# Second layer of a two-layer network: the experts' units taken in pairs through two joined PSUM banks, with rows loaded and outputs stored through ScalarE's queue

**Profiler page.** One profiled execution on the slowest core, in us unless ns is written; L12 is line 12 of the kernel. 1 busy time (PEld: TensorE's weight loads), 2 busy tenths in 40 slices (PEclk: granted clock), 3 DMA queues, 4 the chain that ended last, 5 costly groups with the idle time before them and its releaser, 6 DMA issues. The chain is left out here.

```text
span 1193.9 us, 12805 instructions
## 1 busy us (share of the span) xinstructions
PE 854.5 (72%) x3620; PEld 408.9 (34%) x3620; DVE 926.5 (78%) x1285; ACT 641.9 (54%) x904; POOL 603.7 (51%) x358
## 2 busy tenths in 40 slices
PE   3767788779887765857867868867768868854654
PEld 1123233233342323333444444444435435411211
DVE  2567887877978556897768978978768967989896
ACT  0022312123122523685786997997787887972430
POOL 1021122031112672375657755567757858579986
PEclk9759989788897977689878989989979978975655
DMA  4887757757370264767766766667876777656661
GB/s 124 209 176 168 179 157 160 192 155 164 91 183 10 73 169 107 165 156 180 194 203 178 208 201 156 176 194 177 208 205 162 183 208 176 225 133 129 132 145 31
DMA packets 102850, 192.31 MB, mean 161 GB/s; under 512 B 13147, under 2 KB 68124, under 8 KB 90364
## 3 DMA queue, kind: packets, MB, share of 16 engines
q1 hardware_dynamic: 91516, 183.07, 59.0%
q0 software_dynamic: 11264, 8.43, 4.2%
HBM read 146.80 MB, written 32.06 MB: 150 GB/s over the span
## 5 line engine op out<-in xcount | busy, mean ns | idle before, releaser
L1671 POOL TENSOR_TENSOR hs<-hs,c_rep 128x1024 f32<-128x1024 f32 x123 | 302.9, 2462 | 178.6 <-DVE hs L1913 178.5
L1904 DVE TENSOR_TENSOR p_s_du<-p_s_du,b_rep 128x512 f32<-128x512 f32 x256 | 175.0, 684 | 58.2 <-PE p_s_du L2019 57.9
L2019 PE MATMUL p_s_du<-block_in,spread 96*128 96x512 bf16 x256 | 112.4, 442 | 110.2 <-DVE hs L1913 109.9
L1913 DVE TENSOR_TENSOR_SCAN hs<-decays,p_s_du 128x512 f32<-128x512 f32 x132 | 161.1, 1220 | 13.2
L1913 DVE TENSOR_TENSOR_SCAN hs<-slots,p_s_du 128x512 f32<-128x512 f32 x100 | 122.0, 1220 | 13.1 <-ACT slots L1810 3.4
L1706 POOL DMA_INDIRECT y_xr<-moe_sums,position x64 | 108.5, 1695 | 16.8 <-issue 9.0
L802 DVE TENSOR_TENSOR value_prod<-p_eb_y_acc,v 128x512 f32<-128x512 f32 x128 | 83.7, 683 | 42.3 <-PE p_eb_y_acc L1109 39.9
L2053 PE MATMUL p_a_g<-xgt,wm 128*128 128x256 f32 x192 | 61.4, 449 | 67.1 <-ACT xgt L1816 57.9
L1810 ACT ACTIVATE decays<-decays,a_neg 128x512 f32<-128x512 f32 x132 | 92.3, 715 | 26.7 <-DMA decays<-dt_rows 20.1
L2019 PEld LDWEIGHTS p_s_du<-block_in,spread 96*128 96x128 bf16 x256 | 26.1, 102 | 221.8 <-DVE hs L1913 190.1
L513 POOL TENSOR_TENSOR sc<-ex,ex_part 128x1024 f32<-128x1024 f32 x8 | 17.0, 2128 | 166.7 <-ACT ex_part L619 166.7
(11 more groups left out here) (193 smaller groups left out, 1690.2 us busy)
## 6 DMA issues: line engine op xcount, KB each, us to landing
decays<-dt_rows SPq DMA_DIRECT2D x33, 1024.0 KB
qb<-rq_rows SPq DMA_DIRECT2D x32, 1024.0 KB, 13.2
slots<-dt_rows SPq DMA_DIRECT2D x25, 1024.0 KB
wm<-in_wmoe SPq DMA_DIRECT2D x48, 384.0 KB, 13.7
moe_rows<-zeros SPq DMA_DIRECT2D x8, 774.0 KB, 6.2
xg<-moe_rows SPq DMA_DIRECT2D x48, 129.0 KB, 13.4
stack<-ex_part SPq DMA_DIRECT2D x96, 64.0 KB
block_in<-y_part SPq DMA_DIRECT2D x192, 32.0 KB
```

What stands on the lines that cost most here:

```text
L1671: nc.gpsimd.tensor_tensor(hs[:, n:n + 2], hs[:, n:n + 2], c_rep[p][:].unsqueeze(1).to_broadcast([128, 2, T]), ALU.mult)\
L1904: nc.vector.tensor_tensor(p_du[:, k % 2], p_du[:, k % 2], b_rep[p][:], ALU.mult).then_inc(dbu_done.sem, 1)
L1913: nc.vector.tensor_tensor_scan(hs[:, n % NA], home(8 * (b - 1) + k // 4)[:, bass.ts(j, T)], p_du[:, k % 2], 0.0, ALU.mult, ALU.add).then_i ...
L2019: nc.tensor.matmul(p_du[:, k % 2], spread[:, i], block_in[:, (2 * b + s) % NB, j], start=True, stop=True).then_inc(du_full.sem, 1)
```

**Timings so far.**

| | before |
|---|---|
| median of 3 runs | 1196.74 us (1195.35 to 1203.39) |
| the profiled execution's own time | 1195.64 us |
| its span in the trace | 1193.9 us |
| TensorE busy | 854.5 us (72%) |
| VectorE busy | 926.5 us (78%) |
| ScalarE busy | 641.9 us (54%) |
| GpSimd busy | 603.7 us (51%) |
| TensorE's mean granted clock | 0.832 of full speed |

**Reference program.**

```python
def step(hst, inp):                       # mixer: 256 channels x 16 states, over 512 tokens
    dt_t, B_t, C_t, u_t = inp
    dA = jnp.exp(dt_t[..., None] * A)
    dBu = dt_t[..., None] * B_t[:, None, :] * u_t[..., None]
    hst = dA * hst + dBu
    y = jnp.einsum('bdn,bn->bd', hst, C_t)
    return (hst, y)
...
gates = jax.nn.sigmoid(xf @ Wg)           # 8 experts, the best 2 of each token, and one shared
vals, idx = jax.lax.top_k(gates, TOP_K)
vals = vals / vals.sum(axis=-1, keepdims=True)
w = jnp.zeros((T, E), x.dtype).at[jnp.arange(T)[:, None], idx].add(vals)
shared = jax.nn.silu(xf @ Ws1) * (xf @ Ws3) @ Ws2
h = jax.nn.silu(jnp.einsum('td,edf->tef', xf, We1)) * jnp.einsum('td,edf->tef', xf, We3)
routed = jnp.einsum('tef,efd,te->td', h, We2, w)
out = (shared + routed) / (N_SHARED + TOP_K)
```

**Patch.** Two tiles of a group form one pair, and a pair is one unit: 12 pairs in a group, the last with one tile, since a group now has 23 tiles. The shared expert's two units of a sequence become one. The banks of gate and up become one tensor of two banks, into which first the gate of both tiles and then, when Silu has read it, the up of both tiles is written; the rows are transposed into the bank that also takes the down matmul's output. Silu and VectorE's product handle 1024 columns at a time. The table of steps is written anew, the loads of rows and the stores of outputs are issued by ScalarE, and the mixer's skip writes `yt` where a buffer `y1` stood between.

```diff
-NTILE = 4 * T * 2 // 256 + E
+NTILE = 4 * T * 2 // 256 + E - 1
+NPAIR = (NTILE + 1) // 2
 CLEARS = 4
-CLEAR = NTILE * 256 // CLEARS
-TILES = 8
+CLEAR = NPAIR * 512 // CLEARS
+PAIRS = 4
...
-                 (("p_s_du", [128, 2, T]), ("p_k_misc", [128, T]), ("p_acc_o", [128, T]), ("p_a0_g", [128, T]), ("p_a1_u", [128, T]),
+                 (("p_s_du", [128, 2, T]), ("p_k_misc", [128, T]), ("p_acc_o", [128, T]), ("p_a_gu", [128, 2, T]),
                   ("p_eb_y_acc", [128, 2, T]))}
...
-    NR = 5
-    NX = 6
-    NO = 4
+    NR = 3
+    NX = 3
+    NO = 2
...
+    TURN, GATE = (9, 15, 21, 28), (4, 12, 18, 24, 30)
+    ROWS, WEIGHTS = (1, 6, 13, 21), (4, 10, 16, 22)
+    TAPS = {14: (0, (0,)), 16: (0, (1,)), 17: (0, (2, 3)), 20: (1, (0, 1)), 22: (1, (2,)), 23: (1, (3,))}
+
+
     plan = []
     for b in range(1, B + 1):
...
+        for m in range(1 + PAIRS):
+            pair = PAIRS * (b - 1) + m - 1 if m else None
+            if pair is None or pair < 2 * NPAIR:
+                plan.append((GROUPS * (b - 1) + GATE[m], b, pair, len(plan) + 1))
+    pair_unit = {pair: v for _, _, pair, v in plan if pair is not None}
+    shared_unit = {b: v for _, b, pair, v in plan if pair is None}
+
+    def due(b, k, after):
+
+        return [unit[1:] for unit in plan if unit[0] + after == GROUPS * (b - 1) + k]
+
+    def pair_at(b, k, slots):
+
+        pair = PAIRS * (b - 1) + slots.index(k) if k in slots else 2 * NPAIR
+        return [pair] if pair < 2 * NPAIR else []
+
+    def turned(pair):
+
+        return p_o if pair else p_gu[:, 0]
+
+    def size(pair):
+
+        return 1 if pair is not None and pair % NPAIR == NTILE // 2 else 2
...
         def load_weights(j):
...
+            grp, i = divmod(j, NPAIR)
             r = j % NR
             if j >= NR:
...
+                sp.wait_ge(down_done.sem, down_done.at(pair_unit[j - NR]))
                 hold(sp)
...
+            for t in range(2):
+                e = 2 * i + min(t, size(j) - 1)
+                expert = sp.value_load(tile_expert[0:1, grp, e:e + 1], min_val=0, max_val=E)
+                sp.dma_start(wm[:, r, t], io["wmoe"][bass.ds(expert, 1)].rearrange("o p c -> p (o c)")).then_inc(wm_in[r].sem, 16)
...
-                pool.wait_ge(acc_full.sem, acc_full.at(b - 1))
                 pool.wait_ge(z_done.sem, z_done.at(b))
-            nc.gpsimd.tensor_tensor(yt[:, s], y1[:], sz[p][:, s], ALU.mult).then_inc(y_done.sem, 1)
+            nc.gpsimd.tensor_tensor(yt[:, s], yt[:, s], sz[p][:, s], ALU.mult).then_inc(y_done.sem, 1)
...
+        def load_rows(j):
+            grp, i = divmod(j, NPAIR)
+            if j >= NX:
+                act.wait_ge(os_done.sem, os_done.at(j - NX + 1))
+            if i == 0:
+                for kk in range(2):
+                    act.wait_ge((sent if grp else before["sent"])[kk], 16 * GT)
+                    hold(act)
+            n = size(j)
+            act.dma_start(xg[:, j % NX, 0:2 * n], moe["rows"][grp][512 * i:512 * i + 256 * n].rearrange("(s p) c -> p s c", p=128))\
+                .then_inc(xg_in[j % NX].sem, 16)
+
+        def store_pair(j):
+            grp, i = divmod(j, NPAIR)
+            n = size(j)
+            act.wait_ge(os_done.sem, os_done.at(j + 1))
+            hold(act)
+            act.dma_start(moe["sums"][grp][512 * i:512 * i + 256 * n].rearrange("(s p) d -> p s d", p=128), os[:, j % NO, 0:2 * n])\
+                .then_inc(os_out[j % NO].sem, 16)
+
         def copy_xg(j):
             act.wait_ge(xg_turned.sem, xg_turned.at(j + 1))
             if j >= 2:
-                act.wait_ge(u_full.sem, u_full.at(tile_unit[j - 2]))
-            nc.scalar.activation(xgt[:, j % 2], p_g[:, 0:256], ACT.Copy).then_inc(xg_copied.sem, 1)
-
-        def gate(v):
+                act.wait_ge(u_full.sem, u_full.at(pair_unit[j - 2]))
+            n = size(j)
+            nc.scalar.activation(xgt[:, j % 2, 0:n], turned(j)[:, 0:256 * n].rearrange("p (t r) -> p t r", t=n), ACT.Copy).then_inc(xg_copied.sem, 1)
+
+        def gate(v, j):
 
             act.wait_ge(g_full.sem, g_full.at(v))
-            act.wait_ge(half_done.sem, half_done.at(v - 2))
-            nc.scalar.activation(sg[:, v % 2], p_g[:], ACT.Silu).then_inc(g_read.sem, 1)
+            act.wait_ge(half_done.sem, half_done.at(v - 1))
+            n = size(j)
+            nc.scalar.activation(sg[:, 0:n], p_gu[:, 0:n], ACT.Silu).then_inc(g_read.sem, 1)
 
         def weigh(v, j):
             act.wait_ge(down_done.sem, down_done.at(v))
             act.wait_ge(os_out[j % NO].sem, os_out[j % NO].at(j // NO))
-            for i in range(2):
+            for i in range(2 * size(j)):
                 ins = nc.scalar.activation(os[:, j % NO, i], p_o[:, bass.ts(i, 128)], ACT.Copy, scale=xg[:, j % NX, i, D:D + 1])
...
                 if nxt and k + AHEAD >= GROUPS:
                     decay(b + 1, k + AHEAD - GROUPS)
-                for _, _, j, v in due(b, k, 7):
-                    if j is not None:
-                        copy_xg(j)
-                for _, _, j, v in due(b, k, 6):
-                    gate(v)
-                for _, _, j, v in due(b, k, -1):
+                for j in pair_at(b, k - 1, TURN):
+                    copy_xg(j)
+                if k != 13:
+                    for _, j, v in due(b, k, 1) + (due(b, k, 2) if k == 14 else []):
+                        gate(v, j)
+                for _, j, v in due(b, k, 8):
                     if j is not None:
                         weigh(v, j)
+                        store_pair(j)
+                for j in pair_at(b, k, ROWS):
+                    load_rows(j)
                 if b + 2 <= B:
-                    if k in (24, 26):
-                        convolved(b + 2, (k - 24) // 2)
-                    if k in (28, 30):
-                        gated(b + 2, (k - 28) // 2)
+                    if k in (18, 24):
+                        convolved(b + 2, (k - 18) // 6)
+                    if k in (27, 30):
+                        gated(b + 2, (k - 27) // 3)
...
             dve.wait_ge(gathered.sem, gathered.at(b, 4 * s + 4))
-            dve.wait_ge(y_done.sem, y_done.at(b, s) if s else y_done.at(b - 1))
-            nc.vector.scalar_tensor_tensor(y1[:], u[p][:, s], w["d_skip"][:, s:s + 1], p_y[:], ALU.mult, ALU.add)\
+            dve.wait_ge(acc_full.sem, acc_full.at(b - 1, s + 1))
+            nc.vector.scalar_tensor_tensor(yt[:, s], u[p][:, s], w["d_skip"][:, s:s + 1], p_y[:], ALU.mult, ALU.add)\
                 .then_inc(y1_done.sem, 1)
 
         def half(v, j):
             dve.wait_ge(g_read.sem, g_read.at(v))
             dve.wait_ge(u_full.sem, u_full.at(v))
-            dve.wait_ge(down_done.sem, down_done.at(v - 2))
-            nc.vector.scalar_tensor_tensor(hid[:, v % 2], p_u[:], 1.0 / 3.0 if j is None else 1.0, sg[:, v % 2], ALU.mult, ALU.mult)\
+            dve.wait_ge(down_done.sem, down_done.at(v - 1))
+            n = size(j)
+            nc.vector.scalar_tensor_tensor(hid[:, 0:n], p_gu[:, 0:n], 1.0 / 3.0 if j is None else 1.0, sg[:, 0:n], ALU.mult, ALU.mult)\
                 .then_inc(half_done.sem, 1)
...
             ins.then_inc(gathered.sem, 1)
 
...
+        def turn_pair(j):
             pe.wait_ge(xg_in[j % NX].sem, xg_in[j % NX].at(j // NX + 1))
...
+            if j == 0:
+                pe.wait_ge(half_done.sem, half_done.at(shared_unit[1]))
+            if j == 1:
+                pe.wait_ge(before["route"].sem, before["route"].at(2, 27))
+            if j % PAIRS == 1:
+                pe.wait_ge(xg_copied.sem, xg_copied.at(j))
+            pe.wait_ge(os_done.sem, os_done.at(j - 1 if j % PAIRS else j))
+            for i in range(2 * size(j)):
+                ins = nc.tensor.transpose(turned(j)[:, bass.ts(i, 128)], xg[:, j % NX, i, 0:D], ident[:])
             ins.then_inc(xg_turned.sem, 1)
 
...
+        def gate(v, b, j, t):
             if j is None:
...
+                if t == 0:
                     pe.wait_ge(xt_in[b % 2].sem, xt_in[b % 2].at((b + 1) // 2))
...
+                    pe.wait_ge(half_done.sem, half_done.at(v - 1))
+                ins = nc.tensor.matmul(p_gu[:, t], shared[:, bass.ts(t, 128)], xt[:, b % 2], start=True, stop=True)
+            elif t < size(j):
+                if t == 0:
+                    pe.wait_ge(wm_in[j % NR].sem, wm_in[j % NR].at(j // NR + 1))
+                    pe.wait_ge(xg_copied.sem, xg_copied.at(j + 1))
+                    pe.wait_ge(half_done.sem, half_done.at(v - 1))
+                for f in range(FT1):
+                    ins = nc.tensor.matmul(p_gu[:, t, bass.ts(f, 256)], wm[:, j % NR, t, bass.ts(f, 128)], xgt[:, j % 2, t], start=True, stop=True)
+            if t == size(j) - 1:
+                ins.then_inc(g_full.sem, 1)
+
+        def up(v, b, j, t):
+            if t == 0:
+                pe.wait_ge(g_read.sem, g_read.at(v))
             if j is None:
...
+                ins = nc.tensor.matmul(p_gu[:, t], shared[:, FF1 + 128 * t:FF1 + 128 * t + 128], xt[:, b % 2], start=True, stop=True)
```

(140 more changed lines are left out.)

1 line of the change is left out of this document (removed).

**After the run.** The edit cost 2.9% of the run time.

The changed kernel takes 1237.46 us (median of 10 runs, 1227.62 to 1255.96) against 1202.61 us for the kernel before in the same jobs. The ratio is 1.029, 95% interval 1.024 to 1.034: slower by 2.9%, on the other side of the forecast and above its range. The profiled execution took 1240.68 us, its span is 1238.9 us.

The account below looks back on a forecast made before the run. The second layer's recurrence on VectorE was taken to set the pace, stopped by late broadcasts. 38 us from ScalarE's late work plus VectorE's 3 make 41: 1196.7 - 41 = about 1156 us, range 1122 to 1194.

Parts of the forecast that it names:

- the moved transfers: On ScalarE: 48 added transfer issues, at 0.428 us for a load, cost about 20 us of its time.
- case for the other side: Second layer's units: up waits for Silu, rows loads wait ahead of decays; 64 us lost, about 1220 us; slower, chance 0.11.
- the joined banks: Gate and up share two banks, so up waits for Silu and in-order TensorE holds the next broadcast back; 2 us per unit.
- ScalarE's saving: Second layer: half the table switches go, 82 us less; after added issues some 60 us come free, 38 us on the path.
- The 3 us from VectorE's longer and fewer products: On VectorE: one tile per group goes and products become longer and fewer, some 3 us saved.
- late decays: Follow-up rival, shared unit: Silu stands behind a decay whose 1 MB load is late, and up waits for Silu; no chance given.

**Why the prediction was wrong.**

**The main cause: the rows of a pair land later than the step that transposes them, and in-order TensorE stops there.** In the changed kernel a load of rows took 22.0 us to land in the median and 33.9 us at most, where a single tile had taken 13.4 and 19.4 us. The table of steps gives it 7 to 9 steps, and at the first pairs of sequences 2 to 6 TensorE came to the transposes 16.7 to 26.3 us after the issue, with the rows landing after 26.6 to 33.9. So TensorE stood 56.3 us before transposes, and the broadcast for the next step of the recurrence stood behind them. With the same queue and the same late landing, but the first three loads of a sequence issued 6 to 7 steps earlier, the waits shrank to 3.3 us and the kernel took 1200.8 us, ratio 0.9944 to the kernel before, where the changed kernel had 1.0287. The difference, 0.034 x 1200 = 41 us (37 us by the medians of all runs), is more than the whole loss of 34.9 us. The time from step to step agrees: the steps that follow the first pair's transposes (10, 11 and 16 of the 32) shrank by 4.7 + 1.6 + 2.0 = 8.3 us a sequence, 42 us in the five sequences 2 to 6.

**The step that failed.** The prediction priced the moved transfers by their issue on ScalarE, 48 of them for about 20 us, and then left them out of the path. It did not ask when they land. The kernel before had its answer at hand: one tile landed after 13.4 us and was transposed 25.7 us after its issue in the median, so there were some 12 us to spare in the median; the longest landing was 19.4 us and the shortest lead 13.9 us. A load of twice the rows with nearly the same lead, 26.2 us in the median, used them up. The prediction did name, in its case for the other side, that row loads wait in ScalarE's stream, but priced that case by the joined banks alone.

**ScalarE's saving was sized rightly, and what it gave was taken back.** Its table loads fell by 91 us (82 were forecast) and the waits of the gate matmuls for the copied rows, 57.9 us, vanished. VectorE's idle time at the steps that this mends (9, 11, 15, 17 and 25) fell from 11.6 to 2.6 us a sequence, 45 us in sequences 2 to 6 alone, where 38 were forecast. But at steps 8, 10 and 16 it rose from 1.0 to 16.6 us, 78 us in the same sequences: 6.6 us of the rise, at steps 10 and 16, went with the rows issued earlier, and 9.0 us, at steps 8 and 16, are the waits for up of the next paragraph. ScalarE turned a good part of its free time into waiting for decays: 100 us of waits for their transfers, 49 us before. The 3 us from VectorE's longer and fewer products did not show in its total: busy for 926.5 us before and 928.5 us after.

**The case for the other side was right in direction, and wrong in place.** The prediction's sum held nothing for gate and up sharing two banks; its counter-case gave 2 us of loss to each of 32 units by up waiting for Silu there, 64 us in all. The waits of VectorE's product for up did rise, to 63 us from 20.6 for up and Silu together, but only at the shared unit and at the first pair of a sequence. Copy in the place of Silu, with no table loads in the units, left them at 68 us and the ratio at 1.043, so the table loads are not what they cost. At the shared unit a good part is TensorE's program order: its second up stands behind a gather, the output projection and the next sequence's projection. With both ups in one step and the rows earlier the wait fell from 40.4 to 9.9 us, the step of the shared unit's product from 9.7 to 6.2 us (2.6 before the change), and the kernel took 1181.6 us, ratio 0.984 (0.977 to 0.992); the interval with the rows alone was 0.988 to 1.001, which overlaps a little.

**What stays open.** The paired form can so be made 1.6% faster than before (0.8% to 2.3%), where 3.4% was forecast. At the shared unit's step 3.6 us over the kernel before are left; TensorE still stood 16.0 us there for Silu, in one sequence because a decay's transfer had held ScalarE for 13.83 us, so late decays stay a rival for this part. Step 16 takes 7.7 us where it was 3.0. Neither was tried further. The kernel before with only the row loads moved to ScalarE was slower by 1.5% (0.2% to 2.8%), though its rows landed sooner, in 10.8 us, and no transpose waited for them; the cause of that was not found. The changed kernel with only the row loads back on SyncE took ratio 1.021 (1.014 to 1.029), though its rows came in time; its one trace, of an execution of 1201.13 us, does not show what cost the slower ones.

**What to carry to other kernels.**

When a transfer is made larger or moved to another queue, price its landing and not its issue: compare the time to landing of the kernel before, scaled to the new number of rows, with the lead in us, read from the trace from the issue to the first use, and lengthen the lead in the same edit. Where an engine works in order, a short wait at a side task stops the main recurrence, so such a task has to be ready well ahead, or stand behind the main work of its step. And when two halves of a result are spread over two steps, look at what stands between them: here the consumer waited for all of it.

**What the runs showed of the hardware.**

A queue with short rows moved slowly beside one with long rows. This is the changed kernel from 792 to 794 us, where ScalarE's queue (q10) loads rows of 516 bytes and SyncE's (q1) moves decays in pieces of 8 KB: packets, MB, share of 16 engines.

```profile
q1 hardware_dynamic: 32, 0.26, 47.1%
q10 hardware_dynamic: 32, 0.02, 4.5%
```

In these 2 us as many packets passed in one queue as in the other, but the long ones took 47.1% of the engines' time and the rows 4.5%. 32 rows moved in 2 us; at this rate the 512 rows of a pair take 32 us, an estimate from these two lines. The load that was in flight took 32.5 us, though not all of it went at one rate: from 766 to 799 us the two queues passed 1587 and 1111 packets. The first load of the layer had little beside it: from 462 to 464.5 us ScalarE's queue passed 528 packets and SyncE's 17, and its 512 rows landed in 2.8 us. The Trainium skill, "DMA: Bandwidth & Descriptors", section on queues, rings and completion order, says that each DMA engine goes round-robin between the queues that have work for it, a packet at a time. In these 2 us the trace agrees, with 32 packets on either side; the same section puts several descriptors into a packet, while here one row answers to one piece of 8 KB. The engines stood idle for the other 48% of the 2 us, so taking turns alone does not account for the pace, and what does is not shown. The number of rows counts in either queue: 256 landed in 10.8 us and 512 in 22.0 through ScalarE's, 256 in 13.4 and 512 in 19.3 through SyncE's, in the median. A run that changes only the size of the decays' pieces was not made, so that their length is the reason is argued and not shown.
